# Sharing the opening's work among the engines and writing the last outputs in place, in an eight-core macaron layer

### Which function is being tuned?

```python
x = x + 0.5 * ffn(layernorm(x))
x = x + attn(layernorm(x))
x = x + 0.5 * ffn(layernorm(x))

def attn(x):    # 16 heads of 64, causal, T = 2048
    q, k, v = (heads(x @ W.T + b) for W, b in ((Wq, bq), (Wk, bk), (Wv, bv)))
    att = softmax(where(causal, q @ k.T / 8, -inf))
    return merge(att @ v) @ Wp.T + bp

def ffn(x):     # every token goes to two experts that share one matrix
    scores = softmax(x @ W_gate)            # 7 columns
    w = top2(scores) / top2(scores).sum(-1)
    return x @ W_shared.T + moe(x, w, W_expert) + bias
```

### What was edited?

Four of the 24 first weight casts go from ScalarE to GpSimd, and a second semaphore counts them. Three norms of the second layer go from VectorE to ScalarE, each one place earlier in the list, and the four copies of the transposed tiles from ScalarE to VectorE. The second chunk's q stores are issued by ScalarE's queue in place of SyncE's, and four DMA transposes move up by one or two value products. The last two units are multiplied into the projection's input itself; the load takes the other six of that chunk, and the projection's first product waits for the two as it comes to them. `left` goes from 30 to 26.

```diff
+ON_POOL = (17, 19, 21, 23)
@@ a_order
     for n in range(4):
         o += [("f", 0, n, 1), ("s1", n, 1), ("rt", 1, n)]
         one_cast()
-        if n:
-            o.append(("a", 1, n - 1))
+        if n < 3:
+            o.append(("a", 1, n))
             one_cast()
-    o += [("f", 0, 4, 1), ("a", 1, 3)]
+    o += [("f", 0, 4, 1), ("f", 0, 5, 1), ("t", 1, 0), ("t", 1, 1), ("a", 1, 3)]
     one_cast()
-    o += [("f", 0, 5, 1), ("t", 1, 0), ("f", 0, 6, 1), ("t", 1, 1), ("t", 1, 2)]
+    o += [("f", 0, 6, 1), ("t", 1, 2), ("t", 1, 3), ("f", 0, 7, 1)]
     one_cast()
-    o += [("f", 0, 7, 1), ("t", 1, 3)]
...
-            o += [v.pop(0), ("st", 15), ("rt", 0, 14), ("rt", 0, 15), ("a", 0, 14), ("xf", 0, 14), v.pop(0)]
-            o += [("t", 0, 12), ("t", 0, 13), ("a", 0, 15), ("xf", 0, 15), v.pop(0), ("t", 0, 14), ("t", 0, 15)]
+            o += [("t", 0, 12), ("t", 0, 13), v.pop(0), ("st", 15), ("rt", 0, 14), ("rt", 0, 15), ("a", 0, 14), ("xf", 0, 14)]
+            o += [("t", 0, 14), v.pop(0), ("a", 0, 15), ("xf", 0, 15), ("t", 0, 15), v.pop(0)]
...
+DIRECT = NUNIT - 2
+def loaded_by(i):
+    return min(HPN * i + HPN, DIRECT) - 1
@@ make_order
-    left = 30
+    left = 26
...
-            while HPN * e[1] + HPN - 1 not in stored:
+            while loaded_by(e[1]) not in stored:
...
-ON_DVE = {("t", 0, 4), ("t", 0, 5)}
-ON_ACT = {("a", 0, _n) for _n in range(4, 8)}
+ON_DVE = {("t", 0, 4), ("t", 0, 5)} | {("t", 1, _n) for _n in range(4)}
+ON_ACT = {("a", 0, _n) for _n in range(4, 8)} | {("a", 1, _n) for _n in range(3)}
@@ build_program
+        def cast(e, j):
+            m = sum(p <= j for p in ON_POOL)
+            if j - 15 - m:
+                e.wait_ge(a_wc, j - 15 - m)
+            if m:
+                e.wait_ge(g_wc, m)
+        def cast_piece(e, j, copy):
+            w, dc = divmod(j - 16, 8)
+            dst = WP[:, dc, :] if w == 3 else WQKV[:, w, dc, :]
+            if j == 32 or j >= 40:
+                cast(e, j - 1)
+            e.wait_ge(d_wl[WSLOT[j]], 16 * (WUSE[j] + 1))
+            return copy(dst, piece(j))
@@ gpsimd_program
+                elif en[0] == "wc" and en[1] in ON_POOL:
+                    cast_piece(e, en[1], e.tensor_copy).then_inc(g_wc, 1)
...
+                    if u == DIRECT:
+                        filled(e, ("p", 4 * (NCHUNK - 3) + 3, 1))
+                    to = OTT[:, u % 2, :] if u < DIRECT else otc(NCHUNK - 1)[:, u % HPN, :]
                     for h in range(2):
                         f = slice(256 * h, 256 * h + 256)
-                        m = e.tensor_tensor(OTT[:, u % 2, f], OS[:, u % 2, f], RR[:, u % 2, f], ALU.mult)
+                        m = e.tensor_tensor(to[:, f], OS[:, u % 2, f], RR[:, u % 2, f], ALU.mult)
@@ sync_program
-                elif en[0] in ("q", "k") and en[1]:
+                elif en[0] == "k" and en[1] or en[0] == "q" and en[1] > 1:
                     store_qk(e, en)
...
-                elif en[0] == "os":
+                elif en[0] == "os" and en[1] < DIRECT:
...
-                    u = i * HPN + HPN - 1
+                    u = loaded_by(i)
...
-                    e.dma_start(out=otc(i),
-                                in_=od[i].rearrange("h p f -> p h f")).then_inc(d_ol[i % 2], 16)
+                    hps = u - i * HPN + 1
+                    e.dma_start(out=otc(i)[:, 0:hps, :],
+                                in_=od[i, 0:hps].rearrange("h p f -> p h f")).then_inc(d_ol[i % 2], 16)
@@ tensor_program
                     elif kind == "p":
+                        if n == NTILE - 4 and h == 0 and dc >= DIRECT % HPN:
+                            e.wait_ge(g_ot, NUNIT + dc - HPN + 1)
@@ scalar_program
-                elif kind in ("q", "k") and en[1] == 0:
+                elif kind == "k" and en[1] == 0 or kind == "q" and en[1] < 2:
                     store_qk(e, en)
...
-                elif kind == "wc":
...
+                elif kind == "wc" and en[1] not in ON_POOL:
+                    cast_piece(e, en[1], e.copy).then_inc(a_wc, 1)
```

More of the change, by code:

```diff
@@ L680, in build_program @@
         g_ot = sem("g_ot")
+        g_wc = sem("g_wcast")
         def filled(e, entry):
@@ L860, in sync_program @@
                     elif prev >= 16:
-                        e.wait_ge(a_wc, prev - 15)
+                        cast(e, prev)
                     e.dma_start(out=dst, in_=src).then_inc(d_wl[WSLOT[j]], 16)
@@ L895, in sync_program @@
                     if u == 0:
-                        e.wait_ge(a_wc, 24)
+                        cast(e, 39)
                     if PRED[u] >= 0:
@@ L929, in sync_program @@
                     if m < 2:
-                        e.wait_ge(a_wc, 31 + m)
+                        cast(e, 46 + m)
                     if m < NXA:
@@ L1027, in product @@
                         if i == 0:
-                            e.wait_ge(a_wc, 16 if w else 8)
+                            cast(e, 31 if w else 23)
                 else:
@@ L1037, in product @@
                     if n == 0 and h == 0:
-                        e.wait_ge(a_wc, 32)
+                        cast(e, 47)
                 for dc in range(begin, upto):
```

### Where does the old version spend its time?

How to read it: one execution, slowest core, us unless ns; L and a number is a source line. 1 busy time by engine, 2 the same in 40 slices (tenths; PEclk the granted TensorE clock), 3 DMA queues, 4 the chain that set the end, 5 groups by cost and what they waited for, 6 DMA issues and landing times.

```text
span 1244.5 us, 28774 instructions; the slowest of 8 cores (1235.6 to 1244.5 us)
## 1 busy us (share of the span) xinstructions
PE 1157.7 (93%) x9038; PEld 434.5 (35%) x9038; DVE 691.3 (56%) x1238; ACT 743.0 (60%) x936; POOL 526.6 (42%) x790
## 2 busy tenths in 40 slices
PE   5879988999999999999999999999899999999977
PEld 2434333333333333333333333333233333333333
DVE  6664786665556456454545554457555544444545
ACT  4362233557677676676767547676667777777401
POOL 5433744246047125404702626444707072534342
PEclk9789997999999999999999999999999999999989
DMA  9979765795376257438534746656466674847242
GB/s 290 327 241 285 187 164 120 188 253 132 111 195 174 74 166 208 119 120 209 126 90 127 167 122 180 178 193 134 129 175 139 185 211 131 226 111 196 54 142 85
DMA packets 207304, 207.45 MB, mean 167 GB/s; under 512 B 127283, under 2 KB 172339, under 8 KB 207158
## 3 DMA queue, kind: packets, MB, share of 16 engines
q1 hardware_dynamic: 200256, 202.42, 59.7%
q10 hardware_dynamic: 6902, 3.20, 0.9%
HBM read 117.49 MB, written 67.11 MB: 148 GB/s over the span
## 4 chain that ended last, share of the span: by engine, by line
PE 74%; DVE 9%; issue 6%; DMA 4%; ACT 3%; SPq 2%; POOL 1%; DVEq 0%; ACTq 0%; POOLq 0%
PE PS L1054 46%; PE PS L998 11%; PE PS L975 11%; PE PS L1006 4%; DVE BNS L1134 2%; PE PS L1118 1%; DMA ATT<-wte 1%; ACT PT L1352 1%; DVE VST L1216 1%; DMA XT<-XN 1%; DMA XC<-x 1%; DVE XC L1190 1%; DMA WQKV<-od 1%; DVE ATT L1241 1%; DVE QKS L1205 1%
## 5 line engine op out<-in xcount | busy, mean ns | idle before, releaser
L1352 ACT ACTIVATE PT<-PS,MB 128x1024 bf16<-128x1024 f32 (+3 forms) x428 | 401.4, 989 | 138.1 <-PE PS L975 137.8
L825 POOL TENSOR_TENSOR SQ<-QKS 128x256 bf16<-128x256 bf16 x256 | 166.7, 673 | 239.0 <-DVE QKS L1205 208.5
L1054 PE MATMUL PS<-WF,XT 128*128 128x512 bf16 x1024 | 250.5, 391 | 2.9 <-DVE VST L1216 2.8
L1054 PE MATMUL PS<-XT,WQKV 128*128 128x512 bf16 x1024 | 242.7, 382 | 8.3 <-DVE QKS L1205 3.1
L835 POOL TENSOR_TENSOR OTT<-OS,RR 128x256 bf16<-128x256 f32 x128 | 93.0, 747 | 340.9 <-ACT RR L1363 340.8
L1352 ACT ACTIVATE ATT<-PS,MB 128x1024 bf16<-128x1024 f32 x212 | 193.8, 965 | 63.7 <-PE PS L975 62.7
L975 PE MATMUL PS<-ATT 64*128 64x512 bf16 (+3 forms) x1280 | 180.8, 350 | 4.2 <-ACT PT L1352 3.5
L797 POOL TENSOR_TENSOR XC<-XC,BF 128x256 f32<-128x256 f32 x192 | 134.2, 729 | 89.7 <-DVE XN L1163 89.7
L1054 PEld LDWEIGHTS PS<-WF,XT 128*128 128x128 bf16 x1024 | 93.6, 100 | 142.7 <-issue 52.4
L1054 PEld LDWEIGHTS PS<-XT,WQKV 128*128 128x128 bf16 x1024 | 91.5, 98 | 143.2 <-issue 49.7
L1054 PE MATMUL PS<-WQKV,XT 128*128 128x512 bf16 x512 | 124.9, 386 | 7.1 <-DVE VST L1216 6.1
(11 more groups left out here) (104 smaller groups left out, 1076.2 us busy)
## 6 DMA issues: line engine op xcount, KB each, us to landing
XC<-x SPq DMA_DIRECT2D x30, 512.0 KB, 6.4
x1d<-XC SPq DMA_DIRECT2D x30, 512.0 KB, 5.0
XC<-x1d SPq DMA_DIRECT2D x18, 512.0 KB, 7.0
out<-XC SPq DMA_DIRECT2D x18, 512.0 KB, 4.0
ATT<-qd SPq DMA_DIRECT2D x64, 128.0 KB, 3.1
od<-OTT SPq DMA_DIRECT2D x64, 128.0 KB, 3.1
ATT<-kd SPq DMA_DIRECT2D x16, 512.0 KB, 5.3
ATT<-vd SPq DMA_DIRECT2D x16, 512.0 KB, 6.5
```

The source lines that it names most:

```text
L825: i = e.tensor_tensor(SQ[:, m % 8, f], q[:, f], q[:, f], ALU.mult)
L1054: m = e.matmul(sbank(en), a, b, start=(dc == 0), stop=(dc == DCN - 1))
L1352: e.activation(ptile(k)[:, 2 * m:2 * m + 2, off:512], PS[:, S_BANK + 2 * m:S_BANK + 2 * m + 2, off:512], AF.Exp, bias=MB[:, u // HPN, hp % ...
```

### How long did it take before?

| | before |
|---|---|
| Time, median of 3 runs | 1254.27 us |
| The profiled execution's own time | 1246.06 us |
| Span of its slowest core | 1244.5 us |
| PE (TensorE) busy | 1157.7 us, 93% |
| ACT (ScalarE) busy | 743.0 us, 60% |
| DVE (VectorE) busy | 691.3 us, 56% |
| POOL (GpSimd) busy | 526.6 us, 42% |
| Chain that ended last, by engine | PE 74%, DVE 9%, issue 6%, DMA 4%, ACT 3% |

### What did the forecast say?

The prediction took the kernel to be bound by TensorE, so only PE's idle stretches could yield time: 4 + 0.5 + 7.5 = 12 us off 1254.3, about 1242 us, 8 in 10 between 1234 and 1251.

### Faster or slower?

New time over old: 0.9881, so faster.

The changed kernel takes 1239.45 us, the median of 4 runs, against 1253.39 us before; the ratio is 0.9881 with a 95% interval of 0.9833 to 0.9928. That is 13.9 us less by the medians and 14.9 us (9 to 21) by the ratio. One slow run of the changed kernel (1317.43 us, with one half of the cores at a lower clock) is in its median and not in the ratio.

A forecast was written before the change was run, and what follows sets the result against it.

The forecast's parts named there:

- The end: Ahead of the last projection: writing the last two units directly removes PE's wait and slow start, counted at 7.5 us.
- The 0.7 us that were taken off: At the last projection: GpSimd's multiply may come after the bias additions and closely meet PE's seventh matmul; 0.7 us deducted.
- PE's slow start after an idle stretch: Last projection: the 32 matmuls after the wait take 8.92 us against 7.2 us at the later pace; 1.7 us gained.
- The first chunk: Opening, 66 to 110 us: sharing out norms, copies and casts shortens ScalarE's queue, removing 4 of 7.5 us of waits.
- The casts on GpSimd: Opening: a whole weight cast on GpSimd takes up to 2.9 us, against about 1.04 us on ScalarE; four fill about 12 us.
- The fear that the casts there would hold up the first products: Opening: GpSimd's casts delay weight loads and first products; with late multiplies about 1262 us; slower by over 1%: 0.07.
- The second chunk: Second chunk: sooner stores and transposes remove short waits only, counted at 0.5 us.

The follow-up runs named there:

- the opening's part alone: The changed kernel with its end put back (all 64 units stored and loaded, 30 heavy products behind the last attention step): 1249.36 us, ratio 0.9976.
- the first chunk's part alone: The kernel before with three norms on ScalarE one place earlier, the copies on VectorE and four casts on GpSimd: 1250.6 us, ratio 0.9992.
- the end alone: The kernel before with the last two units straight into the projection's input and 26 heavy products behind the attention: 1245.6 us, ratio 0.9941.

### Why was the prediction right, and where its terms were off?

The main cause of the measured gain, about half of it, is the end of the kernel: the last outputs of the attention no longer go out to DRAM and back ahead of the last projection. With the last two units written straight into the projection's input, and nothing else changed but the count of products behind the attention, the kernel takes 7.4 us less (4.0 to 10.8) of the 14.9 us (9 to 21) that the whole change brings. In the traces it is the idle time ahead of the last projection, 5.46 us on the mean of the eight cores, which is gone, and the slow start behind it, 39.66 - 37.82 = 1.84 us: 7.3 us together. The whole change with only the count put back from 26 to 30 took 1238.70 us, as with 26 (ratio 0.9892 against 0.9881), so the direct write carries this part.

Point by point:

- **The end, forecast at 7.5 us** (6.5 of waiting and 1.7 of slow matmuls, less 0.7): right, 7.4 us (4.0 to 10.8), in part by luck. The 0.7 us that were taken off, for a multiplication on GpSimd that would come after its bias additions and too late, did not occur: it does come after them, but they ended at 1188.0 us and it was done at 1189.5 us, 5.3 us before PE got there. The slowest core's wait of 6.55 us was 1.1 us above the mean of 5.46 us, which made up for it.
- **PE's slow start after an idle stretch** was read as a cost of its own, and rightly: with the opening's part alone, which keeps the wait, 32 matmuls took 9.82 us, without the wait 7.07 us. The Trainium skill, TensorE: Matmul & The Clock Gate, "What's actually happening", names 1.2 GHz for an idle and 2.4 GHz for a busy engine. The trace agrees: after 6.48 us of idle time weight loads follow one another at 0.43 us, and 226 ns a matmul is the pace once PE is busy.
- **The first chunk, forecast at 4 us: the term that failed.** The step was to count 4 of the 7.5 us of waits as gone, because ScalarE's queue gets shorter. With this part alone the kernel took 1.0 us less (3.6 less to 1.6 more). From the last weight sum to the first query product the stretch shrank, on the mean core, from 19.63 us to 18.70 us with this part alone (18.11 us without two cores whose granted clock was 0.79 there) and to 18.39 us with the whole change. In the trace of the whole change the copies on VectorE do end earlier, 17.2 us after the sum and not 19.4 us, but ScalarE now does the norms, each with four small activations and a cast, at 3.20 us a tile, where VectorE had 2.55 us a tile (the rows below), and the last norm ends 15.3 us after the sum and not 13.5 us. And the last feed-forward product now stands between the last transpose and the first query product, which starts 1.2 us after the last copy and not 0.25 us. The wait moved: TensorE's wait of 2.9 us for ScalarE's copy is gone, and one of 2.6 us for ScalarE's norm came in its place. The first three norms on VectorE, timeline of the kernel before:

```profile
61.52 0.81 DVE L1163 TENSOR_SCALAR XN<-XC,MV,RS 128x1024 bf16<-128x1024 f32 x1
...
64.07 0.81 DVE L1163 TENSOR_SCALAR XN<-XC,MV,RS 128x1024 bf16<-128x1024 f32 x1
...
66.61 0.81 DVE L1163 TENSOR_SCALAR XN<-XC,MV,RS 128x1024 bf16<-128x1024 f32 x1
```

and on ScalarE, timeline of after:

```profile
63.46 1.24 ACT L1328 ACTIVATE XN<-XC,NMR,RS 128x1024 bf16<-128x1024 f32 x1
...
66.65 1.24 ACT L1328 ACTIVATE XN<-XC,NMR,RS 128x1024 bf16<-128x1024 f32 x1
...
69.85 1.24 ACT L1328 ACTIVATE XN<-XC,NMR,RS 128x1024 bf16<-128x1024 f32 x1
```

- **ScalarE is not simply the wrong place for the norms:** back on VectorE, with the rest of the change in place, the same stretch was 22.1 us. In the new order VectorE waits 0.77 us a tile for ScalarE's reciprocal, and its fourth norm stands behind two copies.
- **The casts on GpSimd, estimated at up to 2.9 us each,** took 1.04 us, as long as on ScalarE. The bound came from a bias addition of 729 ns a quarter tile, and an addition of two tiles is no measure for a cast. The fear that the casts there would hold up the first products is not borne out: with the first chunk's part alone the kernel was not slower, and TensorE's wait for casts in the opening was 2.7 us before and 3.0 us after.
- **The second chunk, forecast at 0.5 us ("short waits only"):** too small, as far as the traces tell. Alone it is worth 2.9 us (0 to 5.6), an interval that still holds 0.5; but the stage around it takes 123.8 and 123.9 us on the mean core without this part, and 120.2 to 121.3 us with it. What was missed is VectorE's wait of 4.2 to 4.5 us for a transpose, issued behind a store in SyncE's queue. It made TensorE wait in turn (2.43 us on the core that was read), and TensorE's clock fell to half behind that on every core; over 200 to 250 us the granted clock was 0.92 on the mean. With the transposes and stores sooner it is 0.96 to 1.00. The transposes and the stores were not tried apart, so it is argued and not shown that the gain hangs on the transposes.

So the mechanism at the end was right, and the total was right because the two errors in the opening, one term too large and one too small, nearly cancel, which is luck: 4 + 0.5 forecast, 3.0 (0.1 to 5.9) measured with both parts together. The parts measured alone, 7.4 and 3.0 us, add up to 10.4 us; the 3.5 to 4.5 us that the whole change shows above this lie inside the intervals, and no run here shows whether the parts help each other. On the mean core the parts do add up: mean spans of 1237.3 us with the end alone, 1240.0 us with the opening alone and 1231.6 us after, from 1245.4 us before, are 8.1 + 5.4 = 13.5 of 13.8 us.

### What carries over to other kernels?

A small result that goes out to DRAM and comes straight back just ahead of the last product costs, as here, the round trip (5.46 us of idle time) and then a slow start of TensorE (1.84 us); writing only the last pieces in place takes both away, and what it is worth can be read off before: the idle time in the row of that product plus the excess of its first matmuls. Work taken off a busy engine gains only down to the next engine's pace for the same tile: work out the new engine's time a tile, with its small instructions, before counting the wait as gone. A wait on another engine (here VectorE's 4.2 to 4.5 us for a transpose queued behind a store) can show on TensorE as a shorter wait with a low clock behind it, so read the granted clock of each stretch beside the waits.

### What did the runs show of the hardware?

A GpSimd cast of a 128x1024 f32 tile to bf16 took 1.04 us, where a GpSimd sum of two such f32 tiles took 2.36 us. Timeline of after:

```profile
36.87 2.36 POOL L740 TENSOR_TENSOR WF<-WP 128x1024 bf16<-128x1024 f32 x1 [10.60 <-DMA WP<-wte]
...
60.26 1.04 POOL L760 CAST WQKV<-WP 128x1024 bf16<-128x1024 f32 x1 [2.40 <-DMA WP<-wtq]
```

The Trainium skill, GPSIMD Engine Reference, "Elementwise — side-by-side cycle accounting", gives 4497 ns for an addition of 2048 f32 elements; half of it, 2.25 us, is an estimate from that page, and the trace's 2.36 us agrees.

One load of the projection's input, 1 MB, took 8.9 us from issue to landing in the kernel before, while output tiles were stored; the changed kernel's load of 768 KB took 5.4 us.
